# A transformer block kernel on Trainium2: the second feed-forward stage with half of its output matmuls in three fp32r passes and its outputs three chunks behind

### What does this kernel compute?

```python
x = x + 0.5 * _L0_ffn_ref(_layernorm(x), W1, b1, W2, b2, ln_gamma, ln_beta, Wr, br)
x = x + _L0_attn_ref(_layernorm(x), Wqkv, bqkv, Wout, bout, proj)
x = x + 0.5 * _L0_ffn_ref(_layernorm(x), W1, b1, W2, b2, ln_gamma, ln_beta, Wr, br)

def _L0_ffn_ref(x, W1, b1, W2, b2, ln_gamma, ln_beta, Wr, br):
...
    logits = jnp.einsum('bsh,he->bse', h, Wr) + br          # h: layer norm of x again
    probs = jax.nn.softmax(logits, axis=-1)                 # 8 experts
    W1s = _stack_expert_params(W1)                          # expert 0 clean, 1 to 7 one perturbed copy
...
    pre = jnp.einsum('bsh,ehf->besf', x, W1s) + b1s[None, :, None, :]
    act = jax.nn.gelu(pre)
    y = jnp.einsum('besf,efh->besh', act, W2s) + b2s[None, :, None, :]
    return jnp.einsum('bse,besh->bsh', probs, y)
```

### What does the change do?

In the second feed-forward stage the outputs of the odd chunks (k = 1, 3, 5, 7) become three fp32r passes: high and low part of W2 by high and low part of the hidden chunk, without low by low. ACT makes the high part (`HIGH_ACT`), POOL the low part of chunks 1 and 7, DVE that of 3 and 5. W2 is split once on POOL, during the attention. `ffn_output` stands three chunks behind `ffn_hidden`, and the outputs 5, 6 and 7 of a tile run among the first three hidden chunks of the next. The split rows of the tiles go by turns to two sets (`xnTh`/`xnTl`, `anTh`/`anTl`). The order on ACT, DVE and POOL is changed to fit: on DVE `probabilities` comes after the split, in the first tile also after `attn_finished(NT - 2)`, `ctx_reciprocal` and `ctx_multiplied`; y of the clean expert is copied by ACT at k = 6 and not 5, and transposed at k = 7 and not 6. Setup tiles that aren't needed later share their space with tiles of the attention. The core of the diff:

```diff
+        w2h = [sb("w2h_clean", [P, FC, P], F32R), sb("w2h_perturbed", [P, FC, P], F32R)]
+        w2l = [sb("w2l_clean", [P, FC, P], F32R), sb("w2l_perturbed", [P, FC, P], F32R)]
...
+        hidh = [qk_stack[:, 0, g, :] for g in range(GROUPS)]
+        hidl = [qk_stack[:, 1, g, :] for g in range(GROUPS)]
+        HIGH_ACT, HIGH_DVE, LOW_POOL, LOW_DVE = (1, 3, 5, 7), (), (1, 7), (3, 5)
...
-            def ffn_body(t, n, first=False):
+            def ffn_body(t, n, first=False, last=False):
 
                 for k in range(K2):
                     e, c = divmod(k, FC)
-                    if k == 6:
-                        xnT_copy(n + 1)
                     if first and k == 1:
                         ctx_copy(NT - 1, 1)
                     act.wait_ge(hid_psum, K2 * t + k + 1)
-                    if k >= 4:
+                    if not (first and k < 4):
                         act.wait_ge(hid_used, K2 * t + k - 3)
                     nc.scalar.activation(hid[k % 4][:, :], H_BANK[k % 3][:, :], ACT.Gelu_apprx_tanh,
                                          bias=b1c[e][:, c:c + 1]).then_inc(hid_ready, 1)
+                    if k in HIGH_ACT:
+                        act.wait_ge(hid_ready, K2 * t + k + 1)
+                        nc.scalar.copy(hidh[k % 4], hid[k % 4][:, :]).then_inc(high_act, 1)
                     if k == 1:
                         act.wait_ge(logT_psum, t + 1)
                         nc.scalar.copy(logT[:, :], L_BANK[:, 0:P]).then_inc(logT_ready, 1)
-                    if k == 5:
+                    if k == 2 and not first:
+                        act.wait_ge(hid_used, K2 * t)
+                        nc.scalar.activation(yT[1][:, :], Y_BANK[1][:, :], ACT.Identity,
+                                             bias=b2c[1][:, 0:1]).then_inc(y_ready, 1)
+                    if k == 5 and not last:
+                        xnT_copy(n + 1)
+                    if k == 6:
                         act.wait_ge(hid_used, K2 * t + FC)
                         nc.scalar.activation(yT[0][:, :], Y_BANK[0][:, :], ACT.Identity,
                                              bias=b2c[0][:, 0:1]).then_inc(y_ready, 1)
-                act.wait_ge(hid_used, K2 * (t + 1))
-                nc.scalar.activation(yT[1][:, :], Y_BANK[1][:, :], ACT.Identity,
-                                     bias=b2c[1][:, 0:1]).then_inc(y_ready, 1)
+                if last:
+                    act.wait_ge(hid_used, K2 * (t + 1))
+                    nc.scalar.activation(yT[1][:, :], Y_BANK[1][:, :], ACT.Identity,
+                                         bias=b2c[1][:, 0:1]).then_inc(y_ready, 1)
...
-            def ffn_body(t, n):
-                second_norm(t, n, rstd2[:, :])
-                rstd_pow(n + 1)
-                pool.wait_ge(z_ready, t - NT + 1)
+            def hid_low(u, k):
+                q = K2 * (u + NT) + k
+                pool.wait_ge(hid_ready, q + 1)
+                if k in HIGH_ACT:
+                    pool.wait_ge(high_act, len(HIGH_ACT) * u + HIGH_ACT.index(k) + 1)
+                else:
+                    pool.wait_ge(high_dve, len(HIGH_DVE) * u + HIGH_DVE.index(k) + 1)
+                nc.gpsimd.tensor_tensor(hidl[k % 4], hid[k % 4][:, :], hidh[k % 4].bitcast(F32),
+                                        ALU.subtract).then_inc(low_pool, 1)
+
+            def ffn_body(u, last=False):
+                t, n = u + NT, u + 2 * NT
+                if not last:
+                    rstd_pow(n + 1)
+                for k in LOW_POOL[:-1]:
+                    hid_low(u, k)
+                pool.wait_ge(z_ready, u + 1)
                 nc.gpsimd.tensor_tensor(ez[:, :, :], two[:, :, :], z[:, :, :], ALU.pow).then_inc(ez_ready, 1)
+                if not last:
+                    second_norm(t + 1, n + 1, rstd2[:, :])
+                hid_low(u, LOW_POOL[-1])
+
+            def split_w2(e):
+                nc.gpsimd.tensor_copy(w2h[e][:, :, :], w2[e][:, :, :]).then_inc(w2_rounded, 1)
+                pool.wait_ge(w2_rounded, e + 1)
+                nc.gpsimd.tensor_tensor(w2l[e][:, :, :], w2[e][:, :, :], w2h[e][:, :, :].bitcast(F32),
+                                        ALU.subtract).then_inc(w2_split, 1)
 
...
-            with pool.Fori(0, NT - 1) as i:
+            with pool.Fori(0, 3) as i:
+                attn_body(i)
+            pool.wait_ge(weights_ready, 2)
+            for e in range(2):
+                split_w2(e)
+            with pool.Fori(3, NT - 1) as i:
                 attn_body(i)
             bout_add(NT - 1)
-            with pool.Fori(0, NT) as i:
-                ffn_body(i + NT, i + 2 * NT)
+            second_norm(NT, 2 * NT, rstd2[:, :])
+            with pool.Fori(0, NT - 1) as i:
+                ffn_body(i)
+            ffn_body(NT - 1, last=True)
...
-            def ffn_body(t, n, tile, following, before):
-
-                if before is not None:
-                    add_expert(t - 1, 1, before)
+            def hid_high(u, k):
+                dve.wait_ge(hid_ready, K2 * (u + NT) + k + 1)
+                V.tensor_copy(hidh[k % 4], hid[k % 4][:, :]).then_inc(high_dve, 1)
+
+            def hid_low(u, k):
+                dve.wait_ge(hid_ready, K2 * (u + NT) + k + 1)
+                if k in HIGH_ACT:
+                    dve.wait_ge(high_act, len(HIGH_ACT) * u + HIGH_ACT.index(k) + 1)
+                else:
+                    dve.wait_ge(high_dve, len(HIGH_DVE) * u + HIGH_DVE.index(k) + 1)
+                V.tensor_tensor(hidl[k % 4], hid[k % 4][:, :], hidh[k % 4].bitcast(F32),
+                                ALU.subtract).then_inc(low_dve, 1)
+
+            def ffn_body(u, following, odd, first=False, last=False):
+                t, n = u + NT, u + 2 * NT
+                if 0 in HIGH_DVE:
+                    hid_high(u, 0)
                 dve.wait_ge(rstd2_ready, t + 1)
-                stats(n + 1, following)
+                if not last:
+                    stats(n + 1, following)
 
                 dve.wait_ge(z_psum, t + 1)
-                step = Steps(dve, z_step, 3 * (t - NT))
+                step = Steps(dve, z_step, 3 * u)
                 raw = L_BANK[:, P:2 * P].rearrange("p (g w) -> p g w", g=SUB)[:, :, 0:E]
                 step(V.tensor_tensor(z[:, :, :], raw, rstd2[:, :].unsqueeze(2).to_broadcast([P, SUB, E]), ALU.mult))
                 step(V.tensor_tensor(z[:, :, :], z[:, :, :], logit_b[:, :].unsqueeze(1).to_broadcast([P, SUB, E]), ALU.add))
                 step(V.tensor_reduce(zmax[:, :], z[:, :, :], AX_X, ALU.max))
                 V.tensor_tensor(z[:, :, :], z[:, :, :], zmax[:, :].unsqueeze(2).to_broadcast([P, SUB, E]),
                                 ALU.subtract).then_inc(z_ready, 1)
-                dve.wait_ge(xnT_psum, n + 1)
-                normalise(n + 1, following)
-                probabilities(t, ez[:, :, :])
-                if before is None:
+                if 2 in LOW_DVE:
+                    hid_low(u, 2)
+                if not last:
+                    normalise(n + 1, following)
+                if not first:
+                    add_expert(t - 1, 1, u - 1)
+                hid_low(u, 3)
+                if 4 in HIGH_DVE:
+                    hid_high(u, 4)
+                    hid_low(u, 4)
+                if first:
                     attn_finished(NT - 2, NT - 2)
                     ctx_reciprocal(NT - 1, range(SUB))
-                dve.wait_ge(hid_psum, K2 * (t + 1))
-                split_xnT(n + 1)
-                if before is None:
                     ctx_multiplied(NT - 1, SUB * NT)
-                add_expert(t, 0, tile)
-                if before is None:
+                hid_low(u, 5)
+                if not last:
+                    if odd:
+                        split_xnT(n + 1)
+                    else:
+                        split_xnT(n + 1, anTh, anTl)
+                if 6 in LOW_DVE:
+                    hid_low(u, 6)
+                probabilities(t, ez[:, :, :])
+                add_expert(t, 0, u)
+                if first:
                     attn_finished(NT - 1, NT - 1)
...
-            def ffn_body(t, n, first):
-                def hidden(k):
-                    e, c = divmod(k, FC)
-                    if k >= 3:
-                        pe.wait_ge(hid_ready, K2 * t + k - 2)
-                    mm3(H_BANK[k % 3][:, :], w1h[e][:, c, :], w1l[e][:, c, :]).then_inc(hid_psum, 1)
-
-                def output(k):
-                    e, c = divmod(k, FC)
-                    pe.wait_ge(hid_ready, K2 * t + k + 1)
-                    last = mm(Y_BANK[e][:, :], w2[e][:, c, :], hid[k % 4][:, :], start=(c == 0), stop=(c == FC - 1))
-                    last.then_inc(hid_used, 1)
-
+            def ffn_hidden(t, k, odd):
+                e, c = divmod(k, FC)
+                pe.wait_ge(hid_ready, K2 * t + (k - 2 if k >= 3 else (k - 1 if k < 2 else -2)))
+                high, low = (anTh, anTl) if odd else (xnTh, xnTl)
```

(107 more changed lines are left out.)

### What did one profiled run look like?

How to read it: one execution, slowest core, us unless ns; L and a number is a source line. 1 busy time by engine, 2 the same in 40 slices (tenths; PEclk the granted TensorE clock), 3 DMA queues, 4 the chain that set the end, 5 groups by cost and what they waited for, 6 DMA issues and landing times.

```text
span 952.2 us, 25002 instructions
## 1 busy us (share of the span) xinstructions
PE 905.1 (95%) x8374; PEld 637.6 (67%) x8374; DVE 645.0 (68%) x1990; ACT 518.1 (54%) x965; POOL 344.1 (36%) x409
## 2 busy tenths in 40 slices
PE   1999999999997999999999999999998999999997
PEld 1555566566666778788788788778865666666664
DVE  6888888765674677787787777777755445445444
ACT  1556666545455656655655656656542555554553
POOL 8344434999911101101111111101021564654653
PEclk9999999999998999999999999999997999999999
DMA  8100000000014343444444433333400000000000
GB/s 207 32 0 0 0 0 0 1 0 0 0 33 102 91 107 94 105 95 110 110 110 110 108 91 91 91 91 99 103 35 11 12 22 22 11 22 22 11 22 22
DMA packets 46689, 52.25 MB, mean 55 GB/s; under 512 B 8000, under 2 KB 25920, under 8 KB 46656
## 3 DMA queue, kind: packets, MB, share of 16 engines
q1 hardware_dynamic: 44640, 51.34, 21.2%
q10 hardware_dynamic: 2016, 0.47, 0.2%
HBM read 5.58 MB, written 4.19 MB: 10 GB/s over the span
## 4 chain that ended last, share of the span: by engine, by line
PE 82%; DVE 7%; issue 5%; ACT 2%; POOL 2%; SPq 1%; DVEq 1%; DMA 0%; ACTq 0%; POOLq 0%
PE bank L1272 12%; PE bank L1347 11%; PE bank L1147 7%; PE bank L1149 6%; PE bank L1148 6%; PE bank L1330 6%; PE bank L1221 5%; PE bank L1180 5%; PE bank L1380 5%; PE bank L1358 5%; DVE aw L977 3%; PE bank L1142 3%; PE bank L1383 2%; PE bank L1155 2%; PE bank L1321 2%
## 5 line engine op out<-in xcount | busy, mean ns | idle before, releaser
L620 POOL TENSOR_TENSOR var_eps<-mean_var,eps_tile 128x4 f32<-128x4 f32 x49 | 9.9, 203 | 473.5 <-DVE mean_var L765 473.5
L977 DVE TENSOR_TENSOR aw<-bank,causal 128x512 f32<-128x512 f32 x256 | 158.7, 682 | 13.1 <-PE bank L1347 11.3
L1347 PEld LDWEIGHTS bank<-qf,kf 64*128 64x128 f32 x2048 | 120.3, 189 | 20.0 <-ACT kf L496 11.2
L1347 PE MATMUL bank<-qf,kf 64*128 64x128 f32 x2048 | 132.6, 280 | 0.0
L504 ACT COPY aw<-bank 128x512 f32<-128x512 f32 x128 | 68.8, 590 | 106.6 <-PE bank L1358 106.6
L496 ACT ACTIVATE qf<-bank 128x512 f32<-128x512 f32 x128 | 77.3, 604 | 47.3 <-PE bank L1330 47.3
L1330 PE MATMUL bank<-qk_stack,proj_parts 128*128 128x512 f32 x256 | 76.5, 421 | 13.1 <-DVE aw L977 11.8
L636 POOL TENSOR_TENSOR ez<-two,z 128x32 f32<-128x32 f32 x16 | 86.9, 5431 | 2.2 <-DVE z L953 2.2
L712 POOL TENSOR_TENSOR ez_all<-two,z_all 128x32 f32 x16 | 86.5, 5440 | 1.0 <-DVE z_all L895 1.0
L1147 PE MATMUL bank<-xnTh,w1h_perturbed 128*128 128x512 f32 x128 | 84.2, 657 | 0.7 <-issue 0.7
L1380 PE MATMUL bank<-aw,v_aug 128*32 128x256 f32 x1024 | 80.2, 385 | 0.0
(11 more groups left out here) (185 smaller groups left out, 1878.4 us busy)
## 6 DMA issues: line engine op xcount, KB each, us to landing
qk_stack<-qk_high SPq DMA_DIRECT2D x128, 128.0 KB, 2.4
qk_stack<-qk_low SPq DMA_DIRECT2D x128, 128.0 KB, 2.4
den<-ctxT SPq DMA_DIRECT2D x32, 128.0 KB, 2.1
ctxv<-ctxT SPq DMA_DIRECT2D x32, 128.0 KB, 2.1
out_x<-x_all SPq DMA_DIRECT2D x16, 256.0 KB, 2.3
x_all<-in_L_attn_x SPq DMA_DIRECT2D x7, 512.0 KB, 7.1
w_clean<-in_L_ffn_W SPq DMA_DIRECT2D x2, 256.0 KB, 3.8
x_all<-in_L_attn_x SPq DMA_DIRECT2D x2, 256.0 KB, 6.8
```

The source lines that it names most:

```text
L977: V.tensor_tensor(blocks, DIAG_BANK[b][e][:, :].rearrange("p (y k t) -> p y k t", y=2, k=2), causal[:, :].unsqueeze(1).unsqueeze(1).to_bro ...
L1347: last = mm(DIAG_BANK[b][e][:, at:at + P], k[rows, cols], q[rows, cols], start=True, stop=True)
```

### How fast was the old version?

| what | before |
|---|---|
| time, median of 3 runs (lowest to highest) | 955.84 us (953.64 to 955.89) |
| the profiled execution: time, span | 953.9 us, 952.2 us |
| PE busy, whole span | 905.1 us (95%) |
| DVE, ACT, POOL busy, whole span | 645.0, 518.1, 344.1 us |
| from 770 to 800 us: PE, DVE, ACT, POOL busy of 30 us | 30.00, 14.06, 15.28, 17.56 us |

### What did the forecast say?

PE was taken to bound the second feed-forward stage. Terms of 10 - 5 + 6 + 0.4 gave about 11 to 12 us less; forecast 944.5 us, between 939.5 and 950 us, faster 0.91.

### What happened to the run time?

Change in run time: -1.5%.

The changed kernel takes 940.41 us (median of 4 runs, 938.54 to 942.00), the kernel before 954.74 us (median of 4 runs); the ratio is 0.9854, 95% interval 0.9837 to 0.9871. That is 14.3 us less; the profiled span went from 952.2 to 936.6 us.

What follows compares the result with a forecast made beforehand.

Steps and rivals of the forecast that it cites:

- The first tile gains about 6 us: First tile of the stage: most of 5.4 us of PE waiting and some of the slow stretch go, about 6 us.
- Both waits stand behind GpSimd's softmax powers: First tile, DVE: work behind PE's 3.46 and 1.94 us waits stood behind POOL's softmax powers and now goes ahead.
- Three passes save 0.16 us each, 10 us in all: Four outputs in each of 16 tiles: three passes cost 0.70 us against 0.86 us for one fp32 output.
- 0.3 us per tile is given back to ScalarE's copy of y: Before y's transposes: the copy reaches PE after 1.0 us, hidden chunk 7 covers 0.70 us; 5 us in all.
- The low parts and the split come in time: Each tile: low parts have three chunks of room, and the split ends over 1 us before the next tile.
- the named way to a slower time: DVE or POOL late with a low part or split: 1 us per tile, 16 us, near 960 us; slower 0.04.
- The last tile drops its needless transposes, 0.4 us: Last tile of the second feed-forward stage: its needless transposes are dropped, 0.4 us less.

### Why was the prediction right in its direction and too small in one term?

It forecast 944.5 us (939.5 to 950); 940.41 us was measured, 14.3 us under the kernel before, where it had summed 11 to 12.

**The main cause of the measured gain is the order of VectorE's work in the first tile of the stage**, and only after it the three passes that name the change. With that order alone put into the kernel before, the kernel took 944.50 us against 953.88 us, 9.4 us less; by the trace that tile lost 10.4 us. The three passes are worth nearly as much by themselves, 10.1 us by the trace, but about half of that was given back to the layout that came with them (0.33 of 0.64 us in each tile).

- *The first tile gains about 6 us.* This is the term that was mis-sized; it measured 10.4 us. The prediction took most of the two PE waits (3.46 and 1.94 us) and only some of the slow stretches behind them. All of both went. The granted clock of the kernel before was 0.51 for 6.02 us behind the first wait and 0.65 for 4.81 us behind the second, and those alone cost 4.6 us by an estimate from the clock, 4.7 us by the rows of the same work at the full rate. With the new order it is 1.00 through the tile. The Trainium skill, "TensorE: Matmul & The Clock Gate", section Terms, takes the penalty of a throttled stretch as its length times the lost share of the clock; the trace agrees, since waits and penalties come to 10.0 us beside 10.4.
- *Both waits stand behind GpSimd's softmax powers.* Half wrong. The first does: VectorE waited 4.55 us for the powers, and with the probabilities alone moved back the kernel before took 947.06 us against 954.38 us, and PE's wait of 3.46 us was gone. The second stood behind the split of the next tile, which waited 3.87 us for the eighth hidden chunk: it stayed at 1.94 us in that run, and went when only the product for the last context was moved ahead of the split (951.21 us against 954.38 us).
- *Three passes save 0.16 us each, 10 us in all.* Right. With all outputs in fp32 again the changed kernel's tile took 14.73 us and not 14.09, 0.64 us for four chunks, and the kernel 949.01 us, 8.6 us more than the changed kernel. The Trainium skill, "FP8 and Floating Point Precision", section TensorE Precision Notes, counts four passes for true fp32. The trace shows less than four of these fp32r passes: 0.86 us against 0.23 us each, a ratio of 3.7. So one pass fewer saves 0.16 and not 0.23 us.
- *0.3 us per tile is given back to ScalarE's copy of y.* Right. With the transposes of y put behind output 4, a tile took 13.77 us and not 14.09, and the kernel 934.76 us, 5.7 us less. The gap itself was 0.25 us in the trace: the transposes started 0.05 us after the copy's end, where the prediction had taken 0.1 us.
- *The low parts and the split come in time.* Right: a mid-stage tile takes 14.09 us where the sum of the terms (14.4 - 0.64 + 0.3) gave 14.06, so no such delay of 1 us, the named way to a slower time, occurred. In a mid-stage tile of the changed kernel the split ended at 842.91, 1.25 us before the first record of the next tile's hidden chunks (844.16).
- *The last tile drops its needless transposes, 0.4 us.* These are of the rows of a next tile that does not exist. The trace shows them gone, 0.4 us of PE in the kernel before; no run separates what that gave.

The steady tiles so gave 14 x 0.31 = 4.3 us, near the 5 us forecast, and the first tile the rest.

### What carries over to other kernels?

A stage that is looped sixteen times can still gain most in its first tile: an engine's fixed order there may put work that PE waits for behind the result of a slow third engine, or behind a wait that only the next step needs. Price such a PE wait with the slow stretch behind it, which here nearly doubled it (4.6 us beside 5.4 us). When outputs are delayed by a chunk, look at what now stands between an operand's last write and its reader: one move behind a matmul that was due anyway gave back 4.4 to 5.7 us.

### What was not expected of the hardware?

After a PE wait of 1.94 us the granted clock fell. In the kernel before with only the probabilities moved back, this was the only PE wait that the profile shows in the tile. The granted clock was 1.00 through the wait (718.15 to 720.09) and 0.50 from 721.50 to 723.00, and the six records behind the wait took 3.93 us; with the product for the last context moved ahead instead, and so without that wait, they took 2.74 us. In the changed kernel, gaps of 0.25 us in each tile, in which PE waited for ScalarE's copy of y, left the clock as it was (1.00 over 70 us). And such a gap hardly shows in the busy time of PE: its row read 69.56 of 70.00 us, while moving the transposes away took 0.31 us off each tile.
